# Longer lead of a max pass and undivided values groups in a fused two-layer attention and FFN kernel

### What does this kernel compute?

```python
def _L0_attn_ref(hidden_states, Wq, bq, Wk, Wv, bv, Wo, bo):   # EMBED_DIM 128, NUM_HEADS 16, HEAD_DIM 8
    q = (hidden_states @ Wq.T + bq) * SCALING
    k = hidden_states @ Wk.T
    v = hidden_states @ Wv.T + bv
    q = q.reshape(bsz, tgt_len, NUM_HEADS, HEAD_DIM)
    scores = jnp.einsum('bthd,bsd->bhts', q, k)
    probs = jax.nn.softmax(scores, axis=-1)
    ctx = jnp.einsum('bhts,bsd->bthd', probs, v)
    return ctx.reshape(bsz, tgt_len, EMBED_DIM) @ Wo.T + bo
...
xn = _layernorm(x)
x = x + _L0_attn_ref(xn, ...) + _L0_ffn_ref(xn, ...)     # silu(xn Wg) * (xn Wu), times Wd
xn = _layernorm(x)
x = x + _L1_attn_ref(xn, ...) + _L1_ffn_ref(xn, ...)     # layer 1: linear attention with cumulative sums
```

### Which lines change?

Before the turns, 80 steps of A are done instead of 44, and the pieces of the FFN are spread over these 80. The maxima of four units, not two, can be kept (negmax, nm_turned, nm_parts). The remaining 432 steps are no longer two a turn: their 864 halves are spread evenly over the 944 places behind the scores of 236 turns. Maxima of the first two units are split on VectorE, the others on GpSimd. A turn's values group is four matmuls of 512 columns after the second score, of the turn two back; before it was two halves of four matmuls of 256 columns, behind the second and behind the fourth score, of the turn before. The probabilities get a third buffer, in the space of qf, and ScalarE waits for the values group of three turns back instead of two. The queue of SyncE orders its loads anew: an operand of A is loaded as soon as its step count allows, between the stores of the queries, each of which has a semaphore of its own.

```diff
-AHEAD = 12
+TURNS = UNITS * GROUPS
+LEAD, RING = 80, 4
...
-        negmax = sb("negmax", [P, 2, HPG, TPC])
+        negmax = sb("negmax", [P, RING, HPG, TPC])
...
+        probs_ring = [probs[:, 0, :, :], probs[:, 1, :, :],
+                      qf[:, 0:4, :]]
...
             for c in range(2, NC):
                 for g in range(HG):
                     store_q(c, g)
-            load_m(0, 0)
...
+                while done < UNITS and A_STEPS * (done - 1) <= STEPS_WITH[c]:
+                    load_a(done)
+                    if done >= 2:
+                        load_m(done - 2)
+                    done += 1
+            for u in range(done - 2, 2):
+                load_m(u)
...
+            act.wait_ge(q_step, 4 * NC)
+            for n in range(TURNS):
+                wait(act, pv_done, n - 2)
+                for k in range(4):
+                    if k == 3 and n % GROUPS == 1 and n > 1:
+                        take_ctx(n // GROUPS - 1)
+                    j = 4 * n + k
+                    act.wait_ge(b_scores, j + 1)
+                    nc.scalar.activation(probs_ring[n % 3][:, k, :], ps[:, b_bank(j), :],
+                                         ACT.Exp).then_inc(exp_done, 1)
...
+                j = 4 * n + k
+                wait(pe, exp_done, j - 2)
+                nc.tensor.matmul(ps[:, b_bank(j), :], kb[rows, par, kt * P:(kt + 1) * P],
                                  qb[rows, par, 4 * slot + k, :], start=True, stop=True
                                  ).then_inc(b_scores, 1)
...
+            def pv(n):
+
+                u, u_g = divmod(n, GROUPS)
                 kt, slot = divmod(u_g, 2)
-                cols = slice(half * CH // 2, (half + 1) * CH // 2)
                 pe.wait_ge(exp_done, 4 * n + 4)
...
                 for q in range(4):
-                    last = nc.tensor.matmul(ps[32 * q:32 * q + 32, 7, cols], v_st[:, par, kt, slot, :],
-                                            probs[:, g % 2, q, cols], start=(u_g == 0 and half == 0),
-                                            stop=(u_g == GROUPS - 1 and half == 1), skip_group_check=True)
-                if half == 1:
-                    last.then_inc(pv_done, 1)
+                    last = nc.tensor.matmul(ps[32 * q:32 * q + 32, 7, :], v_st[:, u % 2, kt, slot, :],
+                                            probs_ring[n % 3][:, q, :], start=(u_g == 0),
+                                            stop=(u_g == GROUPS - 1), skip_group_check=True)
+                last.then_inc(pv_done, 1)
...
-            for a in range(START_A):
-                a_step(a, a, 0)
-                upto = PIECES_FIRST + (pieces - PIECES_FIRST) * (a + 1) // PIECES_STEPS
-                for n in range(done, min(upto, pieces)):
+            for a in range(LEAD):
+                for half in range(2):
+                    a_half(a, half)
+                upto = pieces_upto(a)
+                for n in range(done, min(upto, PIECES)):
                     swiglu0(n)
...
+            for n in range(TURNS):
+                for k in range(4):
+                    b_score(n, k)
+                    h = halves_upto(4 * n + k)
+                    if halves_upto(4 * n + k + 1) > h:
+                        a_half(LEAD + h // 2, h % 2)
+                    if k == 1 and n >= 2:
+                        pv(n - 2)
...
+A_TURNS = TURNS - GROUPS - 4
...
+def pieces_upto(a):
+    return PIECES_FIRST + (PIECES - PIECES_FIRST) * (a + 1) // PIECES_STEPS
...
+A_HALVES = 2 * (UNITS * A_STEPS - LEAD)
...
+def halves_upto(j):
+    return min(A_HALVES, j * A_HALVES // (4 * A_TURNS))
```

More of the change, by code:

```diff
@@ L119, in build @@
         kb = sb("kb", [P, 2, T], BF16)
-        negmax = sb("negmax", [P, 2, HPG, TPC])
+        negmax = sb("negmax", [P, RING, HPG, TPC])
         w_diff = sb("w_diff", [P, 2, D // 2])
-        nm_turned = sb("nm_turned", [P, 2, HPG * TPC])
-        nm_parts = sb("nm_parts", [P, 2, MROWS, HPG * TPC], BF16)
+        nm_turned = sb("nm_turned", [P, RING, HPG * TPC])
+        nm_parts = sb("nm_parts", [P, RING, MROWS, HPG * TPC], BF16)
         ctx_raw = sb("ctx_raw", [P, 2, CH])
@@ L203, in build @@
         k_done = sem("k_done")
-        k_stored = [sem(f"k_stored{n}") for n in range(HG)]
+        k_stored = [sem(f"k_stored{i}") for i in range(PAIRS)]
         v_turned = sem("v_turned")
@@ L210, in build @@
         q_step = sem("q_step")
-        q_stored = [[sem(f"q_stored{n}_{g}") for g in range(HG)] for n in range(2)]
+        q_stored = [[sem(f"q_stored{c}_{g}") for g in range(HG)] for c in range(NC)]
         be_step = sem("be_step")
@@ L275, in address @@
                     eng.compute_val(ap.offset * mybir.dt.size(ap.dtype))
-        def pairs(body):
-            for i in range(PAIRS):
-                body(i)
         def batches(body):
@@ L291, in is_last, with b_bank @@
             return isinstance(b, int) and b == B - 1
-        def is_last_pair(i):
-            return isinstance(i, int) and i == PAIRS - 1
         def gu_bank(at):
             return 4 + at % 3
-        def b_bank(g, k):
-            return 4 + (4 * g + k) % 3
+        def b_bank(j):
+            return 4 + j % 3
         def weigh(eng, op, tc, total, other, runs, s, n):
@@ L311, in split_max @@
         def split_max(eng, ops, u):
-            par = u % 2
-            src, parts = nm_turned[:, par, :], nm_parts[:, par, :, :]
+            r = u % RING
+            src, parts = nm_turned[:, r, :], nm_parts[:, r, :, :]
             eng.wait_ge(negmax_turned, u + 1)
-            wait(eng, m_in[par], 16 * M_LOADS * (u // 2))
+            wait(eng, m_in[u % 2], 16 * M_LOADS * (u // 2 - 1))
             ops.tensor_copy(parts[:, 0, :], src).then_inc(nm_step, 1)
@@ L327, in split_q @@
                 eng.wait_ge(q_f32, c + 1)
-                for g in range(HG):
-                    wait(eng, q_stored[s][g], 64 * (c // 2))
+                if c > 1:
+                    for g in range(HG):
+                        eng.wait_ge(q_stored[c - 2][g], 64)
             wait(eng, q_step, 4 * c + step)
@@ L347, in _, with store_k @@
                              .rearrange("(n p) d -> p n d", p=P)).then_inc(x_loaded[c], 16)
-            def store_k(b, g, stored):
+            def store_k(b, g):
+                stored = k_stored[HG * b + g]
                 rows = k_parts[32 * b:32 * b + HD, :, :]
@@ L362, in store_q @@
                     dst = scr[:, j, u, :, :].rearrange("d h t -> h d t")
-                    sp.dma_start(dst, q_parts[rows, tc, m, :]).then_inc(q_stored[tc][g], 16)
+                    sp.dma_start(dst, q_parts[rows, tc, m, :]).then_inc(q_stored[c][g], 16)
             def stacks(q_dst, k_dst, low, i, par):
@@ L376, in stacks, with load_a @@
                         (k_dst[near, par, :], kn), (k_dst[far, par, :], kf)]
-            def load_a(i, par):
-                u = 2 * i + par
+            def load_a(u):
+                i, par = divmod(u, 2)
                 moves = stacks(qa, ka, UP, i, par)
+                b, g = divmod(i, HG)
+                sp.wait_ge(k_stored[i], 32)
+                sp.wait_ge(q_stored[2 * b + par][g], 64)
                 wait(sp, a_scores, A_STEPS * (u - 1))
@@ L383, in load_a, with load_b @@
                     sp.dma_start(dst, src).then_inc(a_in[par], 16)
-            def load_b(i, par):
-                u = 2 * i + par
+            def load_b(u):
+                i, par = divmod(u, 2)
                 moves = stacks(qb, kb, 0, i, par)
@@ L392, in load_b, with load_m @@
                     sp.dma_start(dst, src).then_inc(b_in[par], 16)
-            def load_m(i, par):
-                u = 2 * i + par
+            def load_m(u):
+                par = u % 2
                 sp.wait_ge(nm_step, MROWS * (u + 1))
@@ L401, in load_m, with store_ctx @@
                         sp.dma_start(dst[:, :, blk, :],
-                                     nm_parts[32 * blk:32 * blk + 32, par, p, :]).then_inc(m_in[par], 16)
-            def store_ctx(i, par):
+                                     nm_parts[32 * blk:32 * blk + 32, u % RING, p, :]).then_inc(m_in[par], 16)
+            def store_ctx(u):
+                i, par = divmod(u, 2)
                 dst = c_scr[ds(i, 1), par, :, :].squeeze(0)
                 address(sp, dst)
-                sp.wait_ge(ctx_taken, 2 * i + par + 1)
+                sp.wait_ge(ctx_taken, u + 1)
                 sp.dma_start(dst, ctx_raw[:, par, :]).then_inc(ctx_stored[par], 16)
@@ L449, in _ @@
             sp.wait_ge(k_done, 1)
-            store_k(0, 0, k_stored[0])
+            store_k(0, 0)
             store_q(0, 0)
-            sp.wait_ge(k_stored[0], 32)
             sp.wait_ge(kb_ones, 32)
-            sp.wait_ge(q_stored[0][0], 64)
-            load_a(0, 0)
+            load_a(0)
             store_q(1, 0)
-            sp.wait_ge(q_stored[1][0], 64)
-            load_a(0, 1)
+            load_a(1)
+            store_k(0, 1)
             for c in range(2):
@@ L462, in _ @@
             sp.wait_ge(v_all_ready, 8)
```

(169 more changed lines are left out.)

### Where does the old version spend its time?

The page is one execution under the profiler, slowest core; times in us unless marked ns, Lnnn a source line. Parts: engine busy times, 40 slices in busy tenths (PEclk is TensorE's granted clock), DMA queues, the critical chain, the costliest instruction groups (busy, mean ns, idle before and its releaser), DMA issues.

```text
span 929.7 us, 17467 instructions
## 1 busy us (share of the span) xinstructions
PE 827.9 (89%) x7025; PEld 281.7 (30%) x7025; DVE 786.6 (85%) x883; ACT 696.6 (75%) x1251; POOL 205.1 (22%) x185
## 2 busy tenths in 40 slices
PE   2899999999999999999999999999998972949494
PEld 1444442222222222222222222222222231616154
DVE  6645577999999999999999999999953069898976
ACT  1644427999999999999999999999997972635360
POOL 5166650000010010010010010001001048374654
PEclk9999998999999999999999999999997995869698
DMA  6063113122123122221231232212211010100001
GB/s 165 16 121 64 46 46 56 33 57 48 37 55 80 25 67 56 48 68 35 57 80 35 47 78 48 47 46 58 47 37 58 1 60 11 33 2 23 0 24 34
DMA packets 38361, 45.33 MB, mean 49 GB/s; under 512 B 12948, under 2 KB 27812, under 8 KB 36744
## 3 DMA queue, kind: packets, MB, share of 16 engines
q1 hardware_dynamic: 35016, 42.50, 20.2%
q10 hardware_dynamic: 2784, 1.58, 0.7%
q0 software_dynamic: 480, 0.14, 0.1%
HBM read 26.10 MB, written 13.63 MB: 43 GB/s over the span
## 4 chain that ended last, share of the span: by engine, by line
PE 75%; DVE 16%; ACT 6%; issue 2%; DMA 1%; SPq 0%; DVEq 0%; ACTq 0%
PE ps L1151 30%; PE ps L1137 27%; DVE arena L951 5%; PE ps L1026 5%; PE ps L1116 5%; ACT probs L742 4%; PE ps L1043 3%; DVE qa L935 2%; DVE arena L961 1%; DMA xres<-_attn_hidden_states_dram 1%; PE ps L1007 1%; DVE arena L943 1%; DVE xres L922 1%; PE ps L1205 1%; PE ps L1225 1%
## 5 line engine op out<-in xcount | busy, mean ns | idle before, releaser
L854 DVE TENSOR_REDUCE negmax<-ps 128x1 f32<-128x1024 f32 x512 | 585.4, 1210 | 49.4 <-PE ps L1116 49.4
L742 ACT ACTIVATE probs<-ps 128x512 f32<-128x512 f32 x1024 | 549.3, 595 | 35.9 <-PE ps L1137 14.2
L1151 PE MATMUL ps<-probs,v_st 128*32 128x256 f32 x4096 | 330.5, 395 | 10.3 <-ACT probs L742 10.2
L1137 PE MATMUL ps<-qb,kb 50*128 50x512 bf16 x1024 | 313.9, 385 | 4.5 <-ACT probs L742 3.4
L1116 PE MATMUL ps<-ka,qa 48*128 48x512 bf16 x1024 | 310.4, 382 | 1.3 <-DVE negmax L854 1.3
L1151 PEld LDWEIGHTS ps<-probs,v_st 128*32 128x32 f32 x4096 | 81.0, 108 | 228.1 <-ACT probs L742 213.8
L1137 PEld LDWEIGHTS ps<-qb,kb 50*128 50x128 bf16 x1024 | 63.6, 93 | 220.1 <-ACT probs L742 208.8
L1026 PE MATMUL ps<-xnT,wT 128*128 128x512 f32 x192 | 99.7, 647 | 15.3 <-ACT arena L673 13.0
L594 POOL TENSOR_TENSOR arena<-arena 128x512 f32<-128x512 f32 x48 | 69.8, 1460 | 150.2 <-ACT arena L675 149.3
L317 POOL CAST nm_parts<-nm_turned 128x32 bf16<-128x32 f32 x15 | 3.1, 209 | 434.3 <-DVE nm_turned L862 434.3
L1116 PEld LDWEIGHTS ps<-ka,qa 48*128 48x128 bf16 x1024 | 58.6, 94 | 25.6 <-DVE negmax L854 18.1
(11 more groups left out here) (110 smaller groups left out, 512.8 us busy)
## 6 DMA issues: line engine op xcount, KB each, us to landing
qa<-q_near SPq DMA_DIRECT2D x16, 256.0 KB, 4.1
qb<-q_near SPq DMA_DIRECT2D x16, 256.0 KB, 4.3
v_st<-arena SPq DMA_DIRECT2D x16, 256.0 KB, 4.1
c_scr<-ctx_raw SPq DMA_DIRECT2D x16, 256.0 KB, 2.0
xres<-_attn_hidden_states_dram SPq DMA_DIRECT2D x8, 256.0 KB, 6.2
q_near<-arena SPq DMA_DIRECT2D x32, 64.0 KB
q_far<-arena SPq DMA_DIRECT2D x32, 64.0 KB
qa<-q_far SPq DMA_DIRECT2D x16, 128.0 KB, 4.2
```

What stands on the lines that cost most here:

```text
L742: nc.scalar.activation(probs[:, g % 2, k, :], ps[:, b_bank(g, k), :], ACT.Exp).then_inc(exp_done, 1)
L854: nc.vector.tensor_reduce(negmax[:, par, h, tt:tt + 1], ps[:, slot:slot + 2, :], AX.XY, ALU.max, negate=True).then_inc(max_taken, 1)
L1137: nc.tensor.matmul(ps[:, b_bank(g, k), :], kb[rows, par, kt * P:(kt + 1) * P], qb[rows, par, 4 * slot + k, :], start=True, stop=True).then ...
L1151: last = nc.tensor.matmul(ps[32 * q:32 * q + 32, 7, cols], v_st[:, par, kt, slot, :], probs[:, g % 2, q, cols], start=(u_g == 0 and half = ...
```

### What were the times without the change?

| | us |
|---|---|
| time, median of 2 runs (lowest, highest) | 940.56 (932.26, 948.85) |
| profiled execution, its time | 931.5 |
| profiled execution, its span | 929.7 |
| PE busy | 827.9 (89%) |
| DVE busy | 786.6 (85%) |
| ACT busy | 696.6 (75%) |
| POOL busy | 205.1 (22%) |

### Faster or slower?

New time over old: 1.1244, so slower.

The kernel after the change takes 1046.32 us (median of 11 runs), the kernel before 941.71 us (10 runs); the ratio is 1.1244, 95% interval 1.1192 to 1.1296. It is 12% slower. The two profiled executions have spans of 929.7 and 1046.7 us, 117.0 us apart.

| kernel | first exponential | last maximum | last exponential | end |
|---|---|---|---|---|
| before | 144.8 | 684.6 | 745.7 | 929.7 |
| after | 173.3 | 791.6 | 860.1 | 1046.7 |
| difference of the stage's length | +28.5 | +78.5 | +7.4 | +2.6 |

The account below looks back on a forecast made before the run. VectorE was taken to bound the turns, with TensorE and ScalarE just behind. Lead +20 us, turns -19 us and last turns -1 us summed to 0: 933 us predicted, range 914 to 957 us.

Parts of the forecast that it names:

- shorter turns: In the 236 turns with first-pass steps: at 2.22 us a turn, 0.08 less each, they give back 19 us.
- Straddled steps: Slower case in the turns: values group 1.14 us, straddling halves wait for VectorE, turn 2.38, about 968 us; slower chance 0.26.
- The loop through the exponential: In the turns, with three score banks: values group, score 2, exponential, score reusing the bank; 2.21 to 2.25 us a turn.
- The last 20 turns: Turns at the end, freed from the wait for the previous values group: perhaps 1 us gained.
- The lead: Ahead of the turns: 36 more steps at 0.54 us, TensorE's chain without a gap, VectorE not binding; +20 us.
- VectorE as the bound that is relieved: In the turns: 1.83 steps a turn instead of two cut VectorE's need to 2.08 us, from a 2.30 us turn.
- ScalarE's floor of 2.18: In the turns: four exponentials plus context copy need 2.18 us, so at most 0.12 us a turn, 28 us, is won.

### Why was the prediction wrong?

It forecast 933 us, no change, from a longer lead (+20 us) cancelled by shorter turns (-19 us) and a quicker end (-1 us). The time is 1046.32 us, against 930.97 us for the kernel before.

**The main cause of the measured outcome** is the order of TensorE's instructions in a turn. An undivided values group of 0.99 us stands between instructions that other engines wait for, and the spread steps put their two halves on both sides of it in 116 of 236 turns. First half 0.39, values 0.99, score and second half 0.37, maximum 1.24, releases 0.07: a loop of 3.06 us on one pair of banks, which 73 turns take in full, where the kernel before had 2.31 us a turn. With the halves kept on one side of the group and nothing else changed, the turn went from 2.61 to 2.41 us and the time from 1046 to 999 us; with the group divided and nothing else changed, to 2.39 us and 1006 us; with both, to 2.25 us and 961 us. Taking away either one, the undivided group or the spread steps, thus takes away a little over half of the 0.36 us a turn that both together cost; they work through one loop, so the two parts do not simply add. The third buffer and the group of two turns back, which were kept in all these runs, leave the turn at 2.28 us with a lead of 44, no longer than before.

**Straddled steps: the step that failed.** The forecast took every turn at about 2.22 us. It named steps whose halves straddle the values group only as the way to the other side, together with a longer values group, and priced the turn at 2.38 us and the time at 968 us. It never added up their loop. It set the halves of a step against VectorE's average load, 1.83 steps of 1.136 us a turn, and an average load says nothing of how long one pair of banks is held: a straddled step holds its pair from before the values group until its maximum behind it. The durations were all in the trace of before, with the group as twice its half of 0.57 us less one switch. The Trainium skill, "TensorE: Matmul & The Clock Gate", section "The mechanism" (Part 3), says that matmuls start and end in the order of the program, without reordering. The trace agrees: the values group of two turns back starts at 303.50 us in the chain, behind the half that waited for a maximum and started at 303.12 us, although the group has nothing to do with that maximum.

**The loop through the exponential: mechanism right, size wrong.** This loop runs from the values group over the score behind it, its exponential and the score that reuses the bank to the next group. It was forecast at 2.21 to 2.25 us and is 2.39 us. The values group (about 1.0 forecast, 0.99 measured) and the exponential were right. The term for score 1 was 0.2 us, the spacing of scores that follow each other; here score 1 waits for the exponential, and the chain gives it 0.39 us before the group. That turned a forecast gain of 0.08 us a turn into a loss of 0.10 (2.41 against 2.31 measured over 400 us): with aligned steps and the lead of 44, dividing or not dividing the group made 940.91 or 963.57 us.

**The last 20 turns.** They were to gain 1 us. From the last maximum to the last exponential the kernel takes 68.5 us, 7.4 more than before. The loop of 2.39 us against 2.2 explains at most 20 x 0.19 = 3.8 us of it. The chain shows something that the forecast left out, a load that TensorE waits for:

```profile
799.02 3.30 DMA qa<-n_scr
802.32 0.04 issue
802.36 2.08 PE ps L1074 x8
```

This is the operand of the projection of the attention's result (L1074), which stands between the turns. In the queue of SyncE its load now comes behind the loads of the last unit's maxima, which cannot start before the last maximum; before the change it came ahead of them, and TensorE did not wait. Here TensorE waits 3.7 us, and in the other kernels with the new queue 3.8 to 4.2 us. Behind this wait the clock is at 0.50, the 1.2 GHz level, until 815 us. A second stretch at that level, from 825 to 835 us, stands behind a wait for ScalarE and has its like before the change, from 710 to 720 us. A turn there takes 3.69 us (in the chain from 825.47 to 829.16). Over the stretch from the last maximum to the last exponential the granted clock is 0.78 after (first row) and 0.89 before (second row):

```profile
791.60:860.10 68.50, 59.07 (x268) 14.79 (x271) 9.88 (x42) 46.32 (x88) 2.81 (x3) 0.78 0.10 32
684.60:745.70 61.10, 58.03 (x468) 16.07 (x464) 11.27 (x44) 51.14 (x95) 2.81 (x3) 0.89 0.12 36
```

The columns are those named under the lead, below. How the 7.4 us divide between the loop, the wait and the clock was not tested.

**The lead.** +20 us was forecast from 36 steps of 0.54 us; the first exponential came 28.5 us later. A step still takes 0.54 us in the chain of the lead, so the 19.4 us of TensorE work are there. The rest is at the end of the lead, where a few steps stand without a piece of the FFN between them. The windows of the kernel after (stretch and its length; TensorE, its weight loads, VectorE, ScalarE and GpSimd, busy us and instructions; granted clock, DMA share, GB/s) show VectorE full and then the low clock:

```profile
156.00:162.00 6.00, 4.62 (x10) 0.62 (x10) 6.00 (x6) 0.00 (x0) 0.57 (x1) 0.58 0.58 134
162.00:184.00 22.00, 20.71 (x75) 7.87 (x76) 12.29 (x11) 9.02 (x17) 1.26 (x1) 0.50 0.01 2
```

Before, the stretch with the lower clock was shorter:

```profile
136.00:152.00 16.00, 13.86 (x84) 6.74 (x82) 9.26 (x9) 7.52 (x14) 1.26 (x1) 0.68 0.51 96
```

In the kernel after the chain gives 5.85 us to maxima from 155.18 us on, in the kernel before 2.37 us. TensorE waited for them, its clock was then granted at 0.50, the 1.2 GHz level, and the last pieces and first turns ran at that clock for 22 us. So about 3.5 of the other 9 us are the longer wait; that the rest comes from the longer stretch at the low clock is read from these rows, and no run removed it.

**VectorE as the bound that is relieved.** It was right that fewer steps a turn relieve VectorE and that ScalarE and TensorE stand just behind. With the loops removed the turn falls to 2.25 us and no further, and going from a lead of 44 to one of 80 steps won only 0.03 us a turn, 7 us, for 31 us of lead. The forecast of a possible 0.12 us a turn, taken from ScalarE's floor of 2.18, was not reached because TensorE's chain of 0.57 and 0.53 us, twice a turn, is 2.2 us by itself. So even with the steps aligned and the group divided a longer lead loses here: 960.98 us with 80 steps, 940.91 with 44.

### What carries over to other kernels?

For an engine that works in the order of its program, add up the loop through every buffer, not only the load of each engine: what holds the buffer, what stands behind it in the program before it can be freed, and the release. Keep the two halves of one unit of work on the same side of any long instruction, and split a long group where another engine waits for what comes behind it. Before work is moved out of a bound stage, check how far the next bound lies: here 0.03 us a turn was to be had for 0.13 us a turn of lead (31 us over 236 turns). And when a queue of loads is put in a new order, look at each load for what waits behind it: one load moved behind others cost TensorE about 4 us in every kernel with the new queue.

### What did the runs show of the hardware?

Turns that take their pace from a loop can be slower than any engine's load by a wide margin: in 250 to 650 us of the kernel after, TensorE was busy 355.3, VectorE 333.1 and ScalarE 320.6 of 400 us at a granted clock of 1.00. Behind the last maximum, in turns without a first pass, the granted clock varied between kernels: 0.89 over that stretch before the change, 0.78 after it, 0.69 in 700 to 752 us with the group divided, the steps aligned and a lead of 44, and 0.58 in 755 to 818 us with the group divided and the steps spread. In the kernel with the lead of 44, TensorE first waited 4.2 us for a load, and then the clock was at 0.50 from 694 to 730 us although TensorE was recorded as busy for 35.34 of these 36 us. What keeps the clock low for so long, and how much of it comes from the wait ahead of it, was not tested.
